# Gate and up products: two groups' units interleaved by chunk, and one maximum over both

### What does this kernel compute?

```python
xq = _act_fake_quant(x, clip_x[0])                     # x / scale, rounded to whole levels, * scale
gate = jnp.einsum('bsh,ih->bsi', xq, _weight_fake_quant(w_gate))   # h = 256, i = 704
up = jnp.einsum('bsh,ih->bsi', xq, _weight_fake_quant(w_up))
h = _act_fake_quant(jax.nn.silu(gate) * up, clip_down[0])          # scale from max |silu(gate) * up|
...                                                    # over ALL rows (128 * 64 = 8192)
def _act_fake_quant(x, clip_factor):
    scale = jax.nn.sigmoid(clip_factor) * jnp.max(jnp.abs(x)) / QMAX
    return jnp.clip(_ste_round(x / scale), -QMAX - 1.0, QMAX) * scale
```

### What was edited?

The own pair of groups keeps its order. In the seven other pairs the units alternate: chunk 0 of the first group, chunk 0 of the second, chunk 1 of the first, and so on, with the shared rest last. The two products of a chunk are put side by side in a ring of eight buffers (six before), and one VectorE maximum reads both, 1024 elements for each partition. The rest and the own units keep maxima of their own. The maxima follow three units behind, not four. Rounding moves: group 3 after unit 2, and in each later pair the two groups of the next pair after units 0 and 4 of the pair (`ROUND_AFTER`). Who rounds which group, and which units GpSimd multiplies, stays.

```diff
-UNITS = [(g, j) for pair in range(NALL // 2) for g, chunks in ((2 * pair, IC - 1), (2 * pair + 1, IC)) for j in range(chunks)]
+UNITS = [(g, j) for g, chunks in ((0, IC - 1), (1, IC)) for j in range(chunks)]
+OWN_UNITS = len(UNITS)
+REDUCTIONS = [(n,) for n in range(OWN_UNITS)]
+for pair in range(1, NALL // 2):
+    for j in range(IC - 1):
+        REDUCTIONS.append((len(UNITS), len(UNITS) + 1))
+        UNITS += [(2 * pair, j), (2 * pair + 1, j)]
+    REDUCTIONS.append((len(UNITS),))
+    UNITS.append((2 * pair + 1, IC - 1))
+
+def places(size):
+
+    at, before, owner, free = {}, {}, [None] * size, 0
+    for r, units in enumerate(REDUCTIONS):
+        if units[0] < OWN_UNITS:
+            continue
+        w = len(units)
+        free = (free + (free % 2 if w == 2 else 0)) % size
+        for i, n in enumerate(units):
+            at[n] = free + i
+            if owner[free + i] is not None:
+                before[n] = owner[free + i]
+            owner[free + i] = r
+        free = (free + w) % size
+    return at, before
...
-        XQ, NB, SILU, UP, PROD, EARLY, BEHIND, WARMING, KEEPING = 4, 4, 6, 3, 6, 3, 4, 8, 4
+        XQ, NB, SILU, UP, PROD, EARLY, BEHIND, WARMING, KEEPING = 4, 4, 6, 3, 8, 3, 3, 8, 4
...
+        PROD_AT, PROD_BEFORE = places(PROD)
+        ROUND_AFTER = {2: EARLY}
+        for n, (g, j) in enumerate(UNITS):
+            if n >= OWN_UNITS and g % 2 == 0 and j in (0, 2) and g + 2 < NALL:
+                ROUND_AFTER[n] = g + 2 + j // 2
...
-                    if n >= PROD:
-                        pool.wait_ge(max_ready, n - PROD + 1)
-                    pool.tensor_tensor(tile(n), up[:, b % UP, :], silu[:, n % SILU, :], ALU.mult).then_inc(hid_pool, 1)
-                if j == 2 and g + EARLY in WHOLE_BY_POOL:
-                    round_by_pool(g + EARLY)
+                    if n in PROD_BEFORE:
+                        pool.wait_ge(max_ready, PROD_BEFORE[n] + 1)
+                    pool.tensor_tensor(tile(n), up[:, b % UP, :], silu(n), ALU.mult).then_inc(hid_pool, 1)
+                if ROUND_AFTER.get(n) in WHOLE_BY_POOL:
+                    round_by_pool(ROUND_AFTER[n])
...
-                if j == 1 and g + EARLY in WHOLE_BY_DVE:
-                    round_to(g + EARLY)
+                if ROUND_AFTER.get(n) in WHOLE_BY_DVE:
+                    round_to(ROUND_AFTER[n])
...
-            def largest(n):
-
-                g, j = UNITS[n]
-                product_done(dve, n)
-                nc.vector.tensor_reduce(out=part[:, j, g:g + 1], in_=tile(n), axis=AX.X, op=ALU.max, apply_absolute_value=True).then_inc(max_ready, 1)
-
-
-            for pair in range(NALL // 2):
-                c.add(nc.vector.memset(part[:, IC - 1, 2 * pair:2 * pair + 1], 0.0))
-            for n, (g, j) in enumerate(UNITS):
+            def largest(r):
+
+                units = REDUCTIONS[r]
+                g, j = UNITS[units[-1]]
+                for n in units:
+                    product_done(dve, n)
+                values = tile(units[0]) if len(units) == 1 else prod[:, PROD_AT[units[0]]:PROD_AT[units[0]] + 2, :]
+                nc.vector.tensor_reduce(out=part[:, j, g:g + 1], in_=values, axis=AX.XY if len(units) == 2 else AX.X, op=ALU.max,
+                                        apply_absolute_value=True).then_inc(max_ready, 1)
+
+            c.do(nc.vector.memset(part[:, :, :], 0.0))
+            reduced = 0
+            for n in range(U):
                 if n not in BY_POOL:
                     product(n)
-                if n >= BEHIND:
-                    largest(n - BEHIND)
-                if j == 2 and g + EARLY in WHOLE_BY_DVE:
-                    whole(g + EARLY)
-            for n in range(U - BEHIND, U):
-                largest(n)
-            dve.wait_ge(max_ready, U)
+                while REDUCTIONS[reduced][-1] <= n - BEHIND:
+                    largest(reduced)
+                    reduced += 1
+                if ROUND_AFTER.get(n - 1) in WHOLE_BY_DVE:
+                    whole(ROUND_AFTER[n - 1])
+            for r in range(reduced, len(REDUCTIONS)):
+                largest(r)
+            dve.wait_ge(max_ready, len(REDUCTIONS))
```

More of the change, by code:

```diff
@@ L763, in hidden @@
         spare = k["rows"][:, 1:4, :, :].rearrange("p a n d -> p (a n d)")
-        silu = spare[:, 0:SILU * HR].rearrange("p (n r) -> p n r", n=SILU)
-        prod = spare[:, SILU * HR:(SILU + PROD) * HR].rearrange("p (n r) -> p n r", n=PROD)
+        prod = spare[:, 0:PROD * HR].rearrange("p (n r) -> p n r", n=PROD)
+        silu_here = spare[:, PROD * HR:].rearrange("p (n r) -> p n r", r=HR)
+        silu_more = m.sb("silu", [P, PROD + SILU - 12, HR])
         up = m.sb("up", [P, UP, HR])
@@ L791, in hidden, with silu @@
         last_unit = {g: max(n for n, (h, j) in enumerate(UNITS) if h == g or (h == g + 1 and j == IC - 1 and h % 2)) for g in range(NALL)}
+        def silu(n):
+            at = n % SILU
+            return silu_here[:, at, :] if at < 12 - PROD else silu_more[:, at - (12 - PROD), :]
         def tile(n):
@@ L795, in tile @@
             if g >= NOWN:
-                return prod[:, n % PROD, :]
+                return prod[:, PROD_AT[n], :]
             at = 0 if j == IC - 1 else g * HR
@@ L912, in _ @@
                     product_done(act, n - SILU)
-                nc.scalar.activation(silu[:, n % SILU, :], pg[n % NB][:, :], ACT.Silu, scale=k["wxscale"][:, j:j + 1]).then_inc(silu_ready, 1)
+                nc.scalar.activation(silu(n), pg[n % NB][:, :], ACT.Silu, scale=k["wxscale"][:, j:j + 1]).then_inc(silu_ready, 1)
                 if n in BY_POOL:
@@ L949, in product @@
                 dve.wait_ge(silu_ready, n + 1)
-                if n >= PROD:
-                    dve.wait_ge(max_ready, n - PROD + 1)
-                nc.vector.tensor_tensor(tile(n), pu[n % NB][:, :], silu[:, n % SILU, :], ALU.mult).then_inc(hid_dve, 1)
-            def largest(n):
-                g, j = UNITS[n]
-                product_done(dve, n)
-                nc.vector.tensor_reduce(out=part[:, j, g:g + 1], in_=tile(n), axis=AX.X, op=ALU.max, apply_absolute_value=True).then_inc(max_ready, 1)
-            for pair in range(NALL // 2):
-                c.add(nc.vector.memset(part[:, IC - 1, 2 * pair:2 * pair + 1], 0.0))
-            for n, (g, j) in enumerate(UNITS):
+                if n in PROD_BEFORE:
+                    dve.wait_ge(max_ready, PROD_BEFORE[n] + 1)
+                nc.vector.tensor_tensor(tile(n), pu[n % NB][:, :], silu(n), ALU.mult).then_inc(hid_dve, 1)
+            def largest(r):
[9 more added lines that the diff above has]
+            for n in range(U):
                 if n not in BY_POOL:
                     product(n)
-                if n >= BEHIND:
-                    largest(n - BEHIND)
-                if j == 2 and g + EARLY in WHOLE_BY_DVE:
-                    whole(g + EARLY)
-            for n in range(U - BEHIND, U):
-                largest(n)
-            dve.wait_ge(max_ready, U)
+                while REDUCTIONS[reduced][-1] <= n - BEHIND:
[6 more added lines that the diff above has]
+            dve.wait_ge(max_ready, len(REDUCTIONS))
             c.wait()
```

### What does the profiler show before the change?

How to read it: one execution, slowest core, us unless ns; L and a number is a source line. 1 busy time by engine, 2 the same in 40 slices (tenths; PEclk the granted TensorE clock), 3 DMA queues, 4 the chain that set the end, 5 groups by cost and what they waited for, 6 DMA issues and landing times. The chain is left out here.

```text
span 435.8 us, 8641 instructions; the slowest of 8 cores (433.0 to 435.8 us)
## 1 busy us (share of the span) xinstructions
PE 375.2 (86%) x2667; PEld 270.6 (62%) x2667; DVE 326.8 (75%) x888; ACT 261.0 (60%) x753; POOL 247.5 (57%) x476
## 2 busy tenths in 40 slices
PE   4999999999999995998989866476988778888786
PEld 4998899999999992343434322324555556654464
DVE  2366666666677654799999998694898798999883
ACT  1344444444554557998999973016366787787861
POOL 3354466666775551599999863375341432444671
PEclk9999999999999998999999995885989998999899
DMA  7997233122240003920000000068000000000002
GB/s 168 327 299 199 76 97 105 50 86 85 74 147 2 2 2 59 178 56 2 0 0 3 1 0 2 0 128 161 0 2 2 2 2 2 1 2 0 3 24 72
DMA packets 22128, 26.35 MB, mean 60 GB/s; under 512 B 2689, under 2 KB 17474, under 8 KB 22082
## 3 DMA queue, kind: packets, MB, share of 16 engines
q1 hardware_dynamic: 21808, 25.80, 22.8%
q10 hardware_dynamic: 274, 0.00, 0.0%
HBM read 24.65 MB, written 1.15 MB: 59 GB/s over the span
## 5 line engine op out<-in xcount | busy, mean ns | idle before, releaser
L356 PE MATMUL s_gsum<-k_hs,k_w0t 128*128 128x128 f32 x512 | 79.6, 292 | 0.0
L356 PEld LDWEIGHTS s_gsum<-k_hs,k_w0t 128*128 128x128 f32 x512 | 68.6, 195 | 1.6
L342 PE MATMUL s_gsum<-k_hs,k_w0t 128*128 128x128 f32 x504 | 69.1, 280 | 0.2
L342 PEld LDWEIGHTS s_gsum<-k_hs,k_w0t 128*128 128x128 f32 x504 | 63.6, 191 | 6.5 <-ACT k_hs L485 3.5
L913 ACT ACTIVATE k_rows<-a_pg,k_wxscale 128x512 f32<-128x512 f32 x88 | 59.0, 699 | 4.2 <-PE a_pu L871 2.9
L549 POOL TENSOR_SCALAR s_hleak<-k_hs,k_leak 128x128 f32<-128x128 f32 x126 | 48.9, 388 | 20.8 <-ACT k_hs L485 18.7
L485 ACT ACTIVATE k_hs<-s_gsum 128x128 f32<-128x128 f32 x128 | 35.6, 278 | 35.0 <-DVE s_gsum L693 34.3
L493 DVE TENSOR_TENSOR s_gsum<-s_gsum,k_hs 128x128 f32<-128x128 f32 x64 | 19.2, 300 | 46.3 <-ACT s_gsum L480 39.4
L871 PE MATMUL a_pg<-a_xq,k_wgt 128*128 128x512 bf16 x160 | 47.8, 380 | 6.2 <-DVE k_rows L952 4.4
L846 POOL TENSOR_TENSOR k_rows<-a_up,k_rows 128x512 f32<-128x512 f32 x39 | 50.2, 1308 | 4.4 <-ACT a_up L918 3.8
L493 POOL TENSOR_TENSOR s_drive<-s_gate,k_hs 128x128 f32<-128x128 f32 x64 | 29.1, 455 | 40.4 <-ACT s_gate L480 30.7
(11 more groups left out here) (370 smaller groups left out, 778.4 us busy)
## 6 DMA issues: line engine op xcount, KB each, us to landing
k_hs<-in_x_turned_dram SPq DMA_DIRECT2D x16, 512.0 KB, 4.9
k_rows<-g_rows SPq DMA_DIRECT2D x12, 512.0 KB, 12.6
s_wada<-in_L_cond_w_ada_dram SPq DMA_DIRECT2D x1, 1536.0 KB, 9.5
k_rows<-in_L_cond_w_f_dram SPq DMA_DIRECT2D x1, 1024.0 KB, 11.1
k_rows<-n_L_cond_w_f_turned_dram SPq DMA_DIRECT2D x1, 1024.0 KB, 9.5
k_xm<-in_x_own_dram SPq DMA_DIRECT2D x1, 1024.0 KB, 6.6
out_dram<-t_qbd SPq DMA_DIRECT2D x4, 256.0 KB, 2.2
k_rows<-in_L_ffn_w_down_dram SPq DMA_DIRECT2D x1, 704.0 KB, 15.0
```

The lines of the kernel that those rows point to most:

```text
L342: last = nc.tensor.matmul(gsum[t % 2][c][:, 0:P], k["w0t"][:, kc, c * P:(c + 1) * P], state_in(t, kc), start=False, stop=(kc == C - 1))
L356: nc.tensor.matmul(gsum[t % 2][c][:, 0:P], k["w0t"][:, C + kc, c * P:(c + 1) * P], x_step(t, kc), start=False, stop=False)
```

### How long did it take before?

| what | value |
|---|---|
| time, median of 3 runs | 437.65 us (436.56 to 438.02) |
| the profiled execution: its time, its span | 437.55 us, 435.8 us |
| mean granted TensorE clock, die 0 / die 1 | 0.946 / 0.944 |
| from 210 to 260 us, busy: VectorE | 49.31 of 50 us |
| GpSimd | 45.01 of 50 us |
| ScalarE | 46.50 of 50 us |
| TensorE | 45.24 of 50 us |

### What happened to the run time?

New time over old: 1.0127, so slower.

The changed kernel took 443.70 us (median; 442.96 to 444.94) against 437.83 us (436.56 to 442.30) for the kernel before: a ratio of 1.0127, 95% interval 1.0086 to 1.0168, so about 5.6 us slower. One execution of the third experiment took 472.61 us, with four cores at a granted clock of 0.81 to 0.86, and is in no ratio. The gate and up stage alone grew by more than the time did. Counted on each core from the start of the memset of the maxima to the start of the last reduction over them, the stage took 87.0 us before and 93.1 us after (medians of the eight cores).

The account below looks back on a forecast made before the run. VectorE was taken to bound the gate and up stage, with GpSimd a second limit just under it; savings of 0.6 + 0.4 + 0.6 = 1.6 us off 437.65 us gave 436.1 us, range 434.3 to 438.1 us.

Parts of the forecast that it names:

- The step that failed: Gate and up stage: later roundings only shift GpSimd's full stretch by four units, which the end of the stage gives back.
- The way named for a slower time: Pairs need both rounded groups at their start; TensorE waits 1 us at three: about 439.0 us; slower by over 0.3%: 0.14.
- The saving of a merged maximum: VectorE, gate and up stage: 1.18 us replaces 1.26 us, about 0.08 us saved each, 2.8 us for 35 pairs.
- the second limit just under VectorE: Gate and up stage: GpSimd shares the bound from its first rounding to its last, waiting only 0.19 us at a cycle's end.
- a bound on the gain: Where GpSimd is busy throughout, some 2.5 cycles, time falls only by about its waits for VectorE, 0.6 us in all.
- the sum that was forecast: Gains in GpSimd's full stretch, after the last rounding and in the tail: 0.6 + 0.4 + 0.6 = 1.6 us.
- The tail: Six maxima after VectorE's last product, 3.63 us, become two merged and a single, about 3.0 us, 0.6 us less.

Follow-up runs that it names:

- the third experiment: The changed kernel with GpSimd's rounding of groups 6, 10 and 14 two units later: 437.51 us, ratio 0.9985 to the kernel before the change.

### Why was the prediction wrong?

The forecast was 436.1 us, 1.6 us faster, with a range of 434.3 to 438.1 us; the kernel took 443.7 us.

*The main cause.* The change put a GpSimd rounding (of groups 6, 10 and 14, behind the first unit of the pair before theirs) right ahead of the GpSimd product that VectorE's maximum just before its own cast of a rounded group needs. Wait, maximum and cast then stood in one gap of 4.84 us between two VectorE products. Those products free TensorE's PSUM banks; TensorE ran out of them, idled 2.39 us and then ran at 1.2 GHz (on the eight cores after 18 of 24 such waits), and GpSimd, which has no time to spare, idled 2.99 us for the copies of up that ScalarE makes from TensorE's results. This happens three times; on the slowest core the cycle of 22 units (two pairs of groups) went from 21.14 to 23.93 us. With those three roundings put two units later, and nothing else changed, the cycle was 20.91 us and the kernel took 437.51 us, 0.15% less than the kernel before beside it (438.21 us). The change also had the maxima follow three units behind and not four; no run puts the four back, so whether the collision needs the shorter distance is not shown.

*The step that failed.* The prediction said that the later roundings only shift GpSimd's full stretch by four units, which the end of the stage gives back. It weighed the sum of GpSimd's work and not where the pieces fall against VectorE's program order. Before, VectorE waited 1.06 us for GpSimd and cast for 1.18 us too, but with a product in between, so around these places no gap between products was over 2.93 us and TensorE's longest wait was 1.0 us.

*The way named for a slower time failed as well.* It had TensorE waiting 1 us at three pairs for rounded groups, and 439.0 us. The waits of TensorE's weight loads for a group rounded by GpSimd come to 1.0 us in all; its matmuls waited 7.2 us for VectorE to free PSUM at these places. Three pairs was the right count, for another reason.

*The saving of a merged maximum* (one of 1024 elements in place of two of 512) was taken as 0.08 us, from a VectorE cast of 1024 elements that took 1.18 us. A merged maximum takes 1.20 to 1.21 us where two took 1.26, so it saves about 0.06 us, and 35 of them 2.1 us, not 2.8. The cast was a poor yardstick: its 1.18 us held a wait for GpSimd, since the same cast took 0.69 us while GpSimd was idle. With a maximum for every product again, and all else as changed, the kernel took 444.21 us: the merging neither caused the loss nor could have made up for it.

*What held.* GpSimd was the second limit just under VectorE, and a bound on the gain: with the three roundings later the gate and up stage took 85.4 us against 87.0, 1.6 us less, the size of the sum that was forecast. That is luck in part, as the sum held the saving of a merged maximum a third too large, and the time of that kernel was only 0.15% lower. The tail, the maxima left after VectorE's last product, was forecast at 3.0 us and is 2.93 us.

*Two parts of the loss.* With extra matmuls that keep TensorE busy through the gap, the gap unchanged, the stage took 90.1 us in place of 93.1. So the lower clock made 3.0 us of the loss in the stage, and the gap the rest: 90.1 us is still 3.1 us above the kernel before. The time of that kernel, 442.47 us, is only 1.2 us below the 443.70 us of the changed kernel, and their executions overlap (441.66 to 443.55 us and 442.96 to 444.94 us); the parts after the stage vary by core, and this difference is open.

### What carries over to other kernels?

Where engines pass buffers round in a ring, look at the longest gap between two releases, not only at the sum of the work: here, with four PSUM banks each for gate and up and about 0.87 us of TensorE a unit, gaps of 2.9 to 3.2 us between VectorE's products cost TensorE waits of at most 1.0 us, and gaps of 4.14 us (with a maximum for each product again) and 4.84 us (as changed) waits of 2.2 and 2.4 us. When work in one engine's program order is moved, list what the other engines do at that place, and keep a wait and a long off-beat instruction apart by one release. The engine that idles last (here GpSimd, three steps down the chain) is where the cost is read, and rarely where it began.

### What did the runs show of the hardware?

VectorE's cast from int8 to bf16, 1024 elements, took 0.69 us while GpSimd was idle, and up to 1.78 us beside a product of GpSimd. It waits for the running GpSimd instruction to end: issued at 201.15 us in the changed kernel, it ended at 202.92, 0.60 us after the next GpSimd product began (202.32), and that next product took 1.72 us where others take 1.27. With the cast one product later it was issued at 205.53 us and ended at 206.81, 0.59 us after the next product began (206.22), which took 1.74 us. The Trainium skill, page "SBUF — State Buffer", section "Who interferes with whom", says that VectorE and GpSimd share a pair of ports as an exclusive lock, held for a whole instruction, which casts can take; the trace agrees. So a cast's length hangs on the moment at which it is issued: 0.74, 1.28 and 1.77 us for the same cast in three of these kernels.

TensorE's granted clock fell to 1.2 GHz after a single idle time of 2.39 us (2.23 us with a maximum for each product again) between stretches in which it was full, and stayed down for most of 4 us of steady matmuls. It did not do so every time: after the 24 such waits on the eight cores it fell 18 times in the changed kernel and 16 times with a maximum for each product. Two idle times of 0.98 us within 4 us, as before the change, left it at full, and so did one of 1.52 us near the start of the stage with the cast one product later.
